# Splat attention with a mixture of experts on one core: second-half features in group 0, shared rows between routing and experts, ids scattered choice by choice

### What does this kernel compute?

```python
def _layernorm(x, axis=-1, eps=1e-05):
    m = jnp.mean(x, axis=axis, keepdims=True)
    v = jnp.var(x, axis=axis, keepdims=True)
    return (x - m) / jnp.sqrt(v + eps)

# attention, on xn = _layernorm(x), x of (1, 1024, 256), 16 heads of 16, 8 splats per head
def attention(xn):
    q, k, v = heads(xn @ Wq.T), heads(xn @ Wk.T), heads(xn @ Wv.T)
    scores = einsum('bhid,bhjd->bhij', q, k) / sqrt(hd)          # causal mask
    std_out = out_proj(softmax(where(mask, scores, neg)))
    dirn = splat_directions / (norm(splat_directions) + 1e-08)
    def splat_feats(x):
        diff = x[:, :, :, None, :] - splat_positions[None, :, None, :, :]
        gauss = exp(-0.5 * sum(diff * diff, -1) / (scales ** 2)[None, :, None, :])
        dirp = tanh(einsum('bhsnd,hnd->bhsn', diff, dirn))
        return gauss, dirp
    qg, qd = splat_feats(q)
    kg, kd = splat_feats(k)
    splat_attn = (einsum('bhin,bhjn->bhij', amp_b * qg, kg)
                  + directional_strength * einsum('bhin,bhjn->bhij', amp_b * qg * qd, kg * kd))
    gsa_out = out_proj(softmax(where(mask, scores + position_sensitivity * splat_attn, neg)))
    blend = minimum(0.03, sigmoid(gsa_strength) * 0.15)
    return (1.0 - blend) * std_out + blend * gsa_out

# mixture of experts, on the same xn: E = 16 experts, K = 2, I = 176, CAP = 128
def ffn(xt):
    scores = sqrt(softplus(xt @ gate_w.T))
    _, idx = top_k(scores + gate_b, K)
    w = take_along_axis(scores, idx, axis=1)
    w = w / sum(w, axis=1, keepdims=True)
    e = idx.reshape(-1)
    onehot = one_hot(e, E, dtype=int32)
    pos = sum(onehot * (cumsum(onehot, axis=0) - 1), axis=1)     # the slot of a pair in its expert
    valid = pos < CAP
    posc = where(valid, pos, 0)
    buf = zeros((E, CAP, D)).at[e, posc].add(where(valid[:, None], repeat(xt, K, axis=0), 0.0))
    h = silu(einsum('ecd,eid->eci', buf, W1)) * einsum('ecd,eid->eci', buf, W3)
    out = einsum('eci,edi->ecd', h, W2)
    y = (out[e, posc] * (w.reshape(-1) * valid)[:, None]).reshape(T, K, D).sum(axis=1)
    shared = (silu(xt @ Ws1.T) * (xt @ Ws3.T)) @ Ws2.T
    return y + shared

out = x + attention(xn) + ffn(xn)
```

### Which lines change?

- The tasks that make the second half's features move from slots 26 to 41 into slots 2 to 7 and 24, their bf16 parts from slots 31 to 53 into slots 8 to 38.
- The remainders of q and k of the second half (numbers 4 and 5: x minus first part, then minus second part) leave VectorE; GpSimd makes them ahead of the scatters, and has a semaphore of its own for them (late_rest).
- Routing's eight steps are spread over slots 7 to 27 instead of 10 to 36.
- The shared rows leave groups 6 and 7 and run from slot 16 on, two to eight slots (slots 18 to 50), ahead of the first expert. Their weights have a semaphore of their own (ws_in) and lie in the third buffer; experts 0 and 1 are loaded at routing's last step, expert 2 after the last shared row.
- The scatters of the first choice wait only for the first choice's slots, those of the second for both.

```diff
--- before.py
+++ after.py
@@ -148,7 +148,7 @@
         ps = ctx.enter_context(nc.psum_tensor("ps", [P, 8, CH], f32))
         psb = ps[:, :, :].rearrange("p b n -> p (b n)").bitcast(bf16).rearrange("p (b n) -> p b n", b=8)
 
-        par_in, wqk_in, wvo_in = (sem(n) for n in ("par_in", "wqk_in", "wvo_in"))
+        par_in, wqk_in, wvo_in, ws_in = (sem(n) for n in ("par_in", "wqk_in", "wvo_in", "ws_in"))
         consts, ones_set, ones_in = sem("consts"), sem("ones_set"), sem("ones_in")
         dve_step, pool_step = sem("dve_step"), sem("pool_step")
         x_in = [sem(f"x_in{n}") for n in range(NC)]
@@ -174,7 +174,7 @@
         gath_in = [sem(f"gath_in{n}") for n in range(NT)]
         y_out = sem("y_out")
         ident_ready, block_ready = sem("ident_ready"), sem("block_ready")
-        second_rest, second_part = sem("second_rest"), sem("second_part")
+        second_rest, second_part, late_rest = sem("second_rest"), sem("second_part"), sem("late_rest")
         zeros_out, wide_ready = sem("zeros_out"), sem("wide_ready")
         own_in, own_plain, own_plain_read, own_full, own_read = (
             sem(n) for n in ("own_in", "own_plain", "own_plain_read", "own_full", "own_read"))
@@ -218,6 +218,10 @@
             return rest_[:, at, :] if at < 2 else x_of(at)
 
 
+        def rest_at(at):
+            return (late_rest, at - 3) if at in (4, 5) else (second_rest, at + 1 if at < 4 else at - 1)
+
+
         PAIRS = [(ic, 2 * p) for ic in range(NC) for p in range((ic + 1) * TC // 2)]
         NP = len(PAIRS)
         NU = 2 * NP
@@ -243,10 +247,9 @@
         def spread(tasks, first, last):
             return [(first + (last + 1 - first) * n // len(tasks), t) for n, t in enumerate(tasks)]
 
-        def chain(steps, count, at):
-
-            return [(at + NSLOT * (n // 4) + 12 * (n // 2 % 2) + slot, (kind, n))
-                    for n in range(count) for kind, slot in steps[n % 2]]
+        def chain(steps, count, at, period):
+
+            return [(at + period * (n // 2) + slot, (kind, n)) for n in range(count) for kind, slot in steps[n % 2]]
         SHARED = ((("sgu", 2), ("shT", 5), ("sy", 6)), (("sgu", 7), ("shT", 9), ("sy", 10)))
         EXPERT = ((("xT", 0), ("gu", 2), ("hT", 5), ("y", 6)), (("xT", 5), ("gu", 7), ("hT", 9), ("y", 10)))
 
@@ -257,16 +260,17 @@
 
 
 
-        HALF = [(26, ("square", 0)), (28, ("square", 1)), (31, ("p0", 4)), (34, ("p0", 5)),
-                (34, ("feat1", (0, 0))), (35, ("feat1", (0, 1))), (38, ("feat1", (1, 0))), (39, ("feat1", (1, 1))),
-                (41, ("product", 1)), (42, ("p0", 6)), (43, ("p0", 7)),
-                (42, ("rest", 4)), (43, ("rest", 5)), (44, ("p1", 4)), (45, ("p1", 5)), (46, ("third", 4)), (47, ("third", 5)),
-                (48, ("rest", 6)), (49, ("rest", 7)), (50, ("p1", 6)), (51, ("p1", 7)), (52, ("third", 6)), (53, ("third", 7))]
-        S_ROUTE, S_EXPERT, S_SHARED, S_ADD = (10, 36), 2 * NSLOT, 6 * NSLOT, 6 * NSLOT + 12
+        HALF = [(2, ("square", 0)), (3, ("square", 1)),
+                (4, ("feat1", (0, 1))), (5, ("feat1", (1, 1))), (6, ("feat1", (0, 0))), (7, ("feat1", (1, 0))),
+                (8, ("p0", 4)), (9, ("p0", 5)), (14, ("p1", 4)), (17, ("p1", 5)),
+                (24, ("product", 1)), (25, ("p0", 6)), (28, ("p0", 7)), (28, ("rest", 6)), (30, ("rest", 7)),
+                (32, ("p1", 6)), (34, ("p1", 7)), (36, ("third", 6)), (38, ("third", 7))]
+        LAST_FEAT = ("feat1", (1, 0))
+        S_ROUTE, S_SHARED, S_EXPERT, S_ADD = (7, 27), 16, 2 * NSLOT, 6 * NSLOT + 12
         OWN_AT = (0, 3)
         long = HALF + spread([("route", k) for k in range(ROUTE)], *S_ROUTE)
-        long += chain(EXPERT, E, S_EXPERT)
-        long += chain(SHARED, NT, S_SHARED)
+        long += chain(SHARED, NT, S_SHARED, 8)
+        long += chain(EXPERT, E, S_EXPERT, 12)
         long += spread([("add", (k, n)) for n in range(NT) for k in range(2)], S_ADD, 7 * NSLOT + 12)
         AT = {t: at for at, t in long}
         PLAN = []
@@ -288,7 +292,6 @@
         PRE0 = max0 + [("shift", 0)]
         PRE1 = max1[0:LATER]
         AB = 3
-        FIRST_WEIGHTS = ("product", 1)
         OWN_E = next(e for e in range(E) if AT["xT", e] >= OWN_AT[1] * NSLOT)
         UNBANKED = ("add", "route", "square", "p0", "p1", "rest", "third", "product")
         CUM = 4
@@ -442,14 +445,23 @@
                 own_rows_of(0, QB - 1, 1)
             pool.nop(nofuse=True).then_inc(gaps_ready, 1)
 
+            pool.wait_ge(half_free, free_of(LAST_FEAT))
+            for at in (4, 5):
+                pool.wait_ge(first_part, at + 1)
+                nc.gpsimd.tensor_tensor(x_of(at), x_of(at), part_of(at, 0), ALU.subtract).then_inc(late_rest, 1)
+            for at in (4, 5):
+                pool.wait_ge(late_rest, at - 3)
+                pool.wait_ge(second_part, at + 1)
+                nc.gpsimd.tensor_tensor(part_of(at, 2), x_of(at), part_of(at, 1), ALU.subtract).then_inc(part_done[at], 1)
+
             def gather(e):
                 nc.gpsimd.indirect_dma_start(
                     out=xe[:, e % XB, :], out_offset=None, in_=xn_d[:, :],
                     in_offset=bass.IndirectOffsetOnAxis(ap=ids_sb[:, e:e + 1], axis=0)).then_inc(xe_in[e % XB], 16)
 
             pool.wait_ge(ids0_out, 16)
-            pool.wait_ge(slots_ready, 2)
             for k in range(2):
+                pool.wait_ge(slots_ready, k + 1)
                 for n in range(NT):
                     nc.gpsimd.indirect_dma_start(
                         out=ids_d[:, :], out_offset=bass.IndirectOffsetOnAxis(ap=sidx[:, k, n:n + 1], axis=0),
@@ -513,11 +525,11 @@
             load_feature_row(sp, 0, 0, N_F - 1, f_in[0])
             for j in range(N_QK):
                 load_qk_row(sp, 1, 1, j, qk_in[1])
+            sp.dma_start(w13_sb[:, WB - 1, :, :], ws13.rearrange("(k p) i -> p k i", p=P)).then_inc(ws_in, 16)
 
             def expert_in(e):
-                up, down = (w13[e, :, :], w2[e, :, :]) if e < E else (ws13, ws2)
-                sp.dma_start(w13_sb[:, e % WB, :, :], up.rearrange("(k p) i -> p k i", p=P)).then_inc(w_in[e % WB], 16)
-                sp.dma_start(w2_sb[:, e % WB, :, :], down.rearrange("(k p) d -> p k d", p=I2)).then_inc(w_in[e % WB], 16)
+                sp.dma_start(w13_sb[:, e % WB, :, :], w13[e, :, :].rearrange("(k p) i -> p k i", p=P)).then_inc(w_in[e % WB], 16)
+                sp.dma_start(w2_sb[:, e % WB, :, :], w2[e, :, :].rearrange("(k p) d -> p k d", p=I2)).then_inc(w_in[e % WB], 16)
 
             for g in range(NG):
                 for at, tasks in enumerate(PLAN[g]):
@@ -529,13 +541,18 @@
                         elif kind == "y":
                             sp.wait_ge(aux_free, free_of((kind, a)))
                             sp.dma_start(ye_d[a * CAP:(a + 1) * CAP, :], ye[:, a % YB, :]).then_inc(ye_out[a % YB], 16)
-                            if a + WB <= E:
+                            if a + WB < E:
                                 expert_in(a + WB)
-                        elif (kind, a) == FIRST_WEIGHTS:
+                        elif (kind, a) == LAST_FEAT:
+                            sp.wait_ge(aux_full, full_of(LAST_FEAT))
+                            sp.dma_start(w2_sb[:, WB - 1, :, :], ws2.rearrange("(k p) d -> p k d", p=I2)).then_inc(ws_in, 16)
+                        elif (kind, a) == ("route", ROUTE - 1):
                             sp.wait_ge(slots_ready, 2)
-                            sp.wait_ge(aux_full, full_of(("feat1", (1, 1))))
-                            for e in range(WB):
+                            for e in range(WB - 1):
                                 expert_in(e)
+                        elif (kind, a) == ("sy", NT - 1):
+                            sp.wait_ge(aux_free, free_of(("sy", NT - 1)))
+                            expert_in(WB - 1)
 
                     if g and at == 0:
                         sp.wait_ge(gsa_ready, g * NU)
@@ -614,7 +631,7 @@
                 A(part_of(at, 0), x_of(at), ACT.Copy, scale=factor(at)).then_inc(first_part, 1)
 
             def part1(at):
-                act.wait_ge(second_rest, at + 1)
+                act.wait_ge(*rest_at(at))
                 A(part_of(at, 1), rest_of_x(at), ACT.Copy).then_inc(second_part, 1)
 
             for tq in range(NC):
@@ -774,27 +791,31 @@
                         ins = M(b[:, (tl + 1) * E:NT * E].rearrange("p (n e) -> p n e", e=E), ones_b[:, :],
                                 ohs[:, tl:tl + 1, :].to_broadcast((P, left, E)), start=False, stop=tl == NT - 2)
                 elif kind == "feat1":
-                    pe.wait_ge(squares, 6)
+                    if a[1] == 0:
+                        pe.wait_ge(squares, 6)
+                    pe.wait_ge(pro_act, emptied_at(("proj1", (1, 1))))
                     ins = features_of(1, *a, b)
                 elif kind == "xT":
                     pe.wait_ge(xe_in[a % XB], (a // XB + 1) * 16)
                     for k in range(KD):
```

(16 more changed lines are left out.)

### What did one profiled run look like?

The page is one execution under the profiler, slowest core; times in us unless marked ns, Lnnn a source line. Parts: engine busy times, 40 slices in busy tenths (PEclk is TensorE's granted clock), DMA queues, the critical chain, the costliest instruction groups (busy, mean ns, idle before and its releaser), DMA issues.

```text
span 375.2 us, 6171 instructions
## 1 busy us (share of the span) xinstructions
PE 321.1 (86%) x2176; PEld 170.9 (46%) x2176; DVE 235.2 (63%) x624; ACT 195.1 (52%) x276; POOL 58.7 (16%) x78
## 2 busy tenths in 40 slices
PE   0999888799798268999999999899999999999874
PEld 0648533334323144445544554555445544455543
DVE  4767766897848338755765576656755686665232
ACT  1696285567668234555455545453655464545420
POOL 7300000000475121111111111111001770000000
PEclk9998999999999869999999999999999999999995
DMA  7324351432328522626455646354532540000001
GB/s 233 122 43 68 61 94 34 68 63 34 61 45 156 92 62 70 155 66 167 78 157 117 172 89 177 77 157 93 162 63 60 161 132 16 0 2 0 31 29 56
DMA packets 25923, 33.03 MB, mean 88 GB/s; under 512 B 5185, under 2 KB 18689, under 8 KB 25889
## 3 DMA queue, kind: packets, MB, share of 16 engines
q1 hardware_dynamic: 23597, 28.31, 33.7%
q0 software_dynamic: 2128, 4.22, 4.2%
q10 hardware_dynamic: 164, 0.07, 0.1%
HBM read 15.62 MB, written 4.28 MB: 53 GB/s over the span
## 4 chain that ended last, share of the span: by engine, by line
PE 68%; DVE 13%; issue 6%; POOL 4%; DMA 4%; ACT 3%; SPq 0%; DVEq 0%; POOLq 0%
PE ps L862 14%; PE ps L790 8%; PE ps L845 7%; PE ps L799 7%; PE ps L833 6%; PE ps L762 6%; POOL ids_scratch L454 4%; PE ps L690 4%; DVE mx L1153 3%; PE ps L818 2%; PE ps L739 2%; DVE small L1176 2%; PE ps L700 1%; DMA acc<-in_x_dram 1%; ACT arena_p L665 1%
## 5 line engine op out<-in xcount | busy, mean ns | idle before, releaser
L665 ACT ACTIVATE arena_p<-ps 128x1024 f32<-128x1024 f32 (+1 forms) x192 | 148.5, 810 | 92.2 <-PE ps L845 61.8
L1153 DVE TENSOR_REDUCE mx<-ps 128x1 f32<-128x512 f32 (+3 forms) x160 | 89.0, 589 | 17.8 <-PE ps L762 10.0
L862 PE MATMUL ps<-arena_p,v_full 128*32 128x512 f32 (+3 forms) x768 | 71.9, 492 | 0.0
L762 PE MATMUL ps<-stage 96*128 96x512 bf16 (+3 forms) x160 | 49.5, 343 | 8.6 <-DVE mx L1153 3.9
L833 PE MATMUL ps<-stage 98*128 98x512 bf16 (+1 forms) x192 | 50.2, 326 | 6.5 <-ACT arena_p L665 4.1
L845 PE MATMUL ps<-stage 98*128 98x512 bf16 (+1 forms) x192 | 48.0, 332 | 1.5 <-ACT arena_p L665 1.3
L862 PEld LDWEIGHTS ps<-arena_p,v_full 128*32 128x32 f32 x768 | 20.0, 109 | 33.9 <-issue 29.5
L446 POOL DMA_INDIRECT wt<-xn_scratch,ids_sb x16 | 16.1, 1004 | 116.2 <-PE ps L782 65.1
L799 PE MATMUL ps<-arena_o,small 88*128 88x256 f32 x96 | 26.1, 394 | 6.6 <-DVE small L1176 5.9
L670 ACT ACTIVATE small<-ps 128x176 f32<-128x176 f32 x24 | 7.6, 317 | 43.9 <-PE ps L790 43.9
L454 POOL DMA_INDIRECT ids_scratch<-tok,sidx x16 | 15.8, 989 | 86.8 <-DVE sidx L1102 82.2
(11 more groups left out here) (196 smaller groups left out, 408.4 us busy)
## 6 DMA issues: line engine op xcount, KB each, us to landing
w_sb<-in_w_dram SPq DMA_DIRECT2D x16, 352.0 KB
stage<-split SPq DMA_DIRECT2D x48, 96.0 KB, 2.8
stage<-split SPq DMA_DIRECT2D x96, 32.0 KB, 2.6
stage<-split SPq DMA_DIRECT2D x48, 64.0 KB, 2.3
arena_o<-in_w_dram SPq DMA_DIRECT2D x16, 176.0 KB
ye_scratch<-wt SPq DMA_DIRECT2D x16, 128.0 KB, 1.8
stage<-split SPq DMA_DIRECT2D x32, 48.0 KB
acc<-in_x_dram SPq DMA_DIRECT2D x2, 512.0 KB, 4.7
```

The source lines that it names most:

```text
L665: A(to, ps[:, 1 + 2 * s:3 + 2 * s, off:CH], ACT.Exp, scale=SCALE).then_inc(done, 1)
L762: ins = M(b[:, 0:n1 - n0], lhs, ks[0:KR, pr, h, n0:n1], start=True, stop=not diag)
L862: ins = M(ps[c:c + 2 * HD, 0, off:CH], v_full[:, jb + s, g * GH + h, :], of, start=jb + s == 0, stop=end)
L1153: V.reduce_max(mx[:, it // TC, h, it % TC, pc:pc + 1], b[:, 0:n1 - n0], AX.X).then_inc(aux_free, 1)
```

### What were the times without the change?

| what | value |
|---|---|
| time, median of 3 runs | 379.11 us (377.53 to 381.68) |
| the profiled execution's own time | 376.9 us |
| its span | 375.2 us |
| PE (TensorE matmul) busy | 321.1 us, 86% |
| PEld (TensorE weight load) busy | 170.9 us, 46% |
| DVE (VectorE) busy | 235.2 us, 63% |
| ACT (ScalarE) busy | 195.1 us, 52% |
| POOL (GpSimd) busy | 58.7 us, 16% |
| chain that ended last | PE 68%, DVE 13%, issue 6%, POOL 4%, DMA 4%, ACT 3% |

### What was predicted before the run?

TensorE was taken to bound nearly all eight head groups. 11 us (hole and clock) + 16 (last groups and tail) - 15 (groups 0 and 1) = 12, with 1 more for remainders leaving group 2: 366 us, range 356 to 376.

### Did it help?

Run time went down by 2.4%.

The changed kernel takes 369.86 us (median of 10 runs, 365.92 to 372.11) against 378.38 us before (median of 10 runs): ratio 0.9756, 95% interval 0.971 to 0.9801. The profiled execution took 370.86 us, with a span of 369.1 us. A median here takes in every execution, while a ratio leaves out those more than 1.5% above the fastest of their kernel (one of the changed kernel, 372.11 us, and one with GpSimd's subtractions cut, 368.65 us, which is also its profiled one).

The account below looks back on a forecast made before the run.

Parts of the forecast that it names:

- The hole goes and the clock behind it recovers: TensorE's wait for the ids before group 2 (9.5 us) and the reduced clock over group 2 (1.5) go: 11 us gained.
- the ids 5 to 15 us ahead of the group that needs them: Before group 2: even with a longer group 0, the ids are ready 5 to 15 us ahead of it.
- 15 us back in the two last groups, 1 in the tail: Shared rows leave groups 6 and 7, where the exponential and matmul loop leaves new gaps: 15 us back, 1 in the tail.
- 15 us more for groups 0 and 1: Groups 0 and 1 together grow by 15 us; moved work fills their 10.8 us of TensorE idle time only partly.
- GpSimd's subtractions finish ahead of the slots and cost nothing: In group 0, GpSimd's four new subtractions should end before the first slot result; no cost in us was given for them.
- The way to the slower side: VectorE bounds group 0, groups 0 and 1 grow 28 us, ids no earlier than group 2: about 384 us; chance of slower 0.07.

### Why was the prediction right, and which of its terms were off?

The main cause of the measured outcome: TensorE did nothing for 9.4 us before the first expert, waiting for gathered rows, and ran below full clock after it (0.94 over the next group). The change puts work there that stood elsewhere: the shared expert's rows leave the two last head groups and, with the early features, lengthen groups 0 and 1, which stand in front of the first expert. Hole and next group together take 38.6 us instead of 50.5, and the two last groups, without the shared rows, 53.6 instead of 75.1. Of these 33.4 us, 26.4 are paid back in groups 0 and 1; the remaining 6 or 7 are the gain (6.1 us between the spans of the profiled executions, 8.5 between the medians).

The forecast's net gain was 13 us, 12 and 1 more for remainders that leave group 2. Two of its terms missed in opposite directions, by 6.5 us in the two last groups and by 11.4 in groups 0 and 1, and partly cancelled; that 369.86 us lies within 4 us of the forecast 366 owes something to luck.

- **The hole goes and the clock behind it recovers, worth 11 us, and 1 for the remainders that leave group 2.** Right in size: 11.9 us together. The reason was half right. I expected the ids 5 to 15 us ahead of the group that needs them; the first gather was 20.7 us ahead of the first expert's transpose. But that lead does not come from earlier routing: the first scatter started at 99.93 us against 98.18 before, and the transpose came 16.8 us later. With routing put back to its old slots the scatters started at 109.70 us, the hole stayed closed, and the kernel took 369.61 us against 369.86. With the shared rows put back to the end instead, the wait was 1.9 us, but again because the groups in front were longer: the transpose came at 133.71 us against 134.17. Only with routing early in the old kernel, and nothing else, did the ids come earlier: the transpose came at 128.14 us, after a wait of 5.6, and the kernel took 371.08 us. Two remedies for one wait, ids that come sooner and work in front of them, do not add up.
- **15 us back in the two last groups, 1 in the tail.** Too small: groups 6 and 7 gave 11.4 and 10.1 us, 21.5 together, because the loop of exponential and matmul did not leave the gaps I had feared. TensorE was idle there for 3.6 us, less than before (5.7): it stayed busy for 50.0 of 53.6 us, and the matmuls that left had taken 22.7 us, added up one by one. The tail gave nothing (12.0 us against 11.6).
- **15 us more for groups 0 and 1.** This is the term that was mis-sized most: 26.4 us. I had let the moved work fill part of the idle time there, and it filled none: TensorE's busy time over the two groups rose by 22.8 us and its idle time by 3.6 (in group 0 alone from 6.0 to 10.6). Three things stand behind it. The rows add 19.3 us: without them, all else as changed, the two groups took 78.0 us. That is still 7 us more than before for the same number of matmuls, and 5.4 of it is longer busy time at a clock of 0.93 and 0.94. And in group 0 VectorE was the engine in the way: TensorE waited 4.6 us for maxima and 2.6 for results of shared rows, and behind two such waits, of 2.8 and 2.1 us, the clock fell to half, for a mean of 0.90 over group 0; an estimate of the price from that clock and the group's length is at most 0.10 x 53.3 = 5.3 us. That the clock would fall in a group without a hole is what the forecast had left out.
- **GpSimd's subtractions finish ahead of the slots and cost nothing.** These are the remainders of q and k that moved from VectorE to GpSimd. They did finish, 8 us before routing's first slot numbers were ready. What the prediction left out is that VectorE's instructions beside them took 2.20, 0.94 and 2.00 us instead of 0.29, 0.17 and 0.17, 4.5 us in all. That is nearly the 4 x 1.22 us that the remainders would take on VectorE itself, and there the kernel took 367.99 us. Cut to eight columns on GpSimd, which leaves the remainders incomplete, it took 366.19 us.
- **The way to the slower side: VectorE bounds group 0, groups 0 and 1 grow by 28 us, the ids come no earlier than group 2, and the kernel takes about 384 us.** The growth came, 26.4 us, and waits for VectorE with it, but the other terms gave more than it cost, and the ids were 20.7 us ahead, so the kernel still ended faster. The 384 us don't add up either: with the forecast's own 11 + 16 + 1 us given back, 28 us of growth make about 379 and not 384, and the prediction doesn't say where the other 5 come from.

The Trainium skill, "SBUF — State Buffer", section "Who interferes with whom", says that a VectorE instruction with two SBUF inputs contends with a GpSimd instruction that reads SBUF, and that the later one blocks fully until the first is done. The trace agrees for the two instructions with two SBUF inputs (2.20 and 2.00 us, ending with GpSimd's instruction), and a maximum read from PSUM in the same stretch kept its 0.69 us, as a row sum with one SBUF input kept its 0.28. It also says that an instruction with one SBUF input contends only in certain performance modes; the one of 0.94 us has one SBUF input, and no run here shows which mode it ran in.

What stays open: with nothing but the scatters' wait changed, group 0 took 51.3 us in one profiled execution and 53.3 in the other, and such a difference hides the exact price of each part there. The gain of moving the rows (1.4 us by medians, 3.4 by profiles) and that of leaving GpSimd out (1.9 us by medians) lie inside the intervals. The cost of the lower clock was read from busy times and not measured by itself. The early features were never run without early routing and GpSimd's remainders, and a version with the features in their old place and the rows early was not tried, since the rows' weights lie on the memory of the features' squares.

### What carries over to other kernels?

When a change has several parts that all aim at one wait, ask what each would do with the others in place: here late routing was free once other work stood before the first expert, and early routing alone, one line of the plan, gave most of the gain of the whole change. Work moved from a full stage into an emptier one costs less only if the idle engine there is idle for lack of work. In group 0 about half of TensorE's 6.0 idle microseconds were waits for VectorE before the change (2.9 us) and 7.2 of 10.6 after it: more work lengthened those waits, and they brought the clock down. Before an elementwise step is moved to GpSimd to relieve VectorE, set the time by which the GpSimd instructions hold VectorE up against what VectorE would need itself (here 4.5 us against 4.9).

### What did the runs show of the hardware that was not expected?

- A GpSimd subtraction of 128 x 1024 took 2.13 us, VectorE's 1.22 us, and small VectorE instructions with operands in SBUF that fell beside the GpSimd one ended with it: 0.94, 2.00 and 2.20 us in the changed kernel, 1.50 and 2.06 us with routing at its old place. With the GpSimd instruction cut to eight columns they took 0.17 to 0.30 us.
- TensorE's granted clock fell to its lower level (0.50) after single waits that are much shorter than the hole of 9.4 us: after 2.8 us without a matmul, and after 2.1 us, in group 0 of the changed kernel. With routing at its old place 4 us with 0.58 us busy were followed by 4 us at a mean of 0.57. Before the change groups 0 and 1, with a longest wait of 2.1 us for a maximum, kept 1.00: the length of a single wait doesn't settle it.
- The reload of 2,048 ids took from 3.4 to 9.2 us to land in kernels that issue the same transfer; the 9.2 us fell into a stretch (113.9 to 124.2 us, the early routing in the old kernel) in which the 16 DMA engines were 96% busy and moved 184 GB/s. The weights of three experts had been issued from 110.3 us on, just ahead of that reload; before the change they were issued from 112.4 us, and the reload, at 126.15, landed in 3.7 us. So ids that are ready earlier can meet the weights' transfers and lose part of the lead; no run moved the weights alone.
